# The second layer's input formed from the products, and own spectra in two halves, in a two-layer Fourier convolution kernel

### What does this kernel compute?

```python
# x: (8, 32, 512, 512) float32
def _gn(v, G=16, eps=1e-5):
    g = v.reshape(B_, G, C_ // G, H_, W_)
    m = jnp.mean(g, axis=(2, 3, 4), keepdims=True)
    s = jnp.var(g, axis=(2, 3, 4), keepdims=True)
    return ((g - m) / jnp.sqrt(s + eps)).reshape(v.shape)

def _L0_conv_ref(x, coeff_real, coeff_imag, proj):     # m1 = m2 = 32
    Wc = jnp.einsum('or,rijc->oijc', proj, coeff_real) + 1j * jnp.einsum('or,rijc->oijc', proj, coeff_imag)
    x_ft = jnp.fft.rfftn(x, axes=(-2, -1))
    out_modes = jnp.einsum('bcij,oijc->boij', x_ft[:, :, :m1, :m2], Wc[:, :m1, :m2, :])
    out_ft = out_ft.at[:, :, :m1, :m2].set(out_modes)
    return jnp.fft.irfftn(out_ft, s=(H, W), axes=(-2, -1))

def _L1_conv_ref(x, w1_real, w1_imag, w2_real, w2_imag):   # m = 12
    x_ft = jnp.fft.rfft2(x)
    lo = jnp.einsum('bixy,ioxy->boxy', x_ft[:, :, :m, :m], w1)
    hi = jnp.einsum('bixy,ioxy->boxy', x_ft[:, :, -m:, :m], w2)
    ...
    return jnp.fft.irfft2(out_ft, s=(x.shape[-2], x.shape[-1]))

x = x + _L0_conv_ref(_gn(x), ...)
x = x + _L1_conv_ref(_gn(x), ...)
```

### Which lines change?

The columns of `ym` and `sx` are ordered by frequency (2 ky + re/im), no longer by block. `added_input1` no longer multiplies the copied inverse transform `csb` by a table of ones (`add1`), but multiplies `ym` itself by the projection into 32 rows of `lin` at a time, three blocks of 128 columns for each of the arrays 0 and 1. The array 1 needs the sign of one part turned; its rows are scaled by `st1[:, 2]`, a signed copy of the scale, so that scaling takes five instructions and not two. Only the first 32 columns are still copied (`first_column`). `inverse_input0` parts 0, 1 and 2 stand elsewhere in TensorE's order, `own_spectra` is in two halves, and `own_energy` stands one group later. The third output of the second layer is transposed into `const` and not into `ym`.

```diff
-        ym = sb("ym", 512)
+        ym_wide = sb("ym", 514)
+        ym = ym_wide[:, 2:514]
-        o1w = [(turn, 0), (turn, 512), (ym, 0)]
+        o1w = [(turn, 0), (turn, 512), (const, LIN)]
...
-            def own_spectra():
-                pe.wait_ge(s_spec, 3)
-                for k in range(8):
+            def own_spectra(half):
+                if half == 0:
+                    pe.wait_ge(s_spec, 3)
+                for k in range(4 * half, 4 * half + 4):
                     nc.tensor.matmul(sx[:, 64 * k:64 * k + 64], spec[:, P * k:P * k + P], con("pick"),
                                      start=(k == 0), stop=False, skip_group_check=True)
-                nc.tensor.matmul(sx[0:32, 0:1], spec[:, 0:C], con("pick_dc"), start=False, stop=False,
-                                 skip_group_check=True).then_inc(s_xsel, 1)
+                if half:
+                    nc.tensor.matmul(sx[0:32, 0:1], spec[:, 0:C], con("pick_dc"), start=False, stop=False,
+                                     skip_group_check=True).then_inc(s_xsel, 1)
...
-            def added_input1(part):
-                if part == 0:
-                    pe.wait_ge(s_low1, 1)
-                    nc.tensor.matmul(lin[:, 0:K1 * C], con("add1", 0, P, 64), csb[0:64, 0:K1 * C], start=False,
-                                     stop=False, skip_group_check=True)
-                else:
-                    nc.tensor.matmul(lin[:, 0:C], con("add1_first", 0, P, 64), csb[0:64, 0:C], start=False, stop=False,
-                                     skip_group_check=True)
-                    nc.tensor.matmul(lin[:, 0:C], con("add1_swap", 0, P, 64), view(csb, 1, [[2, NP], [-1, 2]], 64),
-                                     start=False, stop=True, skip_group_check=True).then_inc(s_yl, 1)
+            def first_column():
+                nc.tensor.matmul(pa[0:64, 0:C], ym[:, 0:64], proj_bd[:, 0:C], start=True, stop=True)\
+                    .then_inc(s_first1, 1)
+            def added_input1():
+                for k in range(K1 // 4):
+                    for arr in range(2):
+                        lhs = view(ym, 64 * k - arr, [[1, 32]])
+                        nc.tensor.matmul(lin[32 * arr:32 * arr + 32, P * k:P * k + P], lhs, proj_bd[:, :],
+                                         start=False, stop=False, skip_group_check=True)
+            def added_first():
+                pe.wait_ge(s_low1, 1)
+                nc.tensor.matmul(lin[:, 0:C], con("add1_first", 0, P, 64), csb[0:64, 0:C], start=False, stop=False,
+                                 skip_group_check=True)
+                nc.tensor.matmul(lin[:, 0:C], con("add1_swap", 0, P, 64), view(csb, 1, [[2, NP], [-1, 2]], 64),
+                                 start=False, stop=True, skip_group_check=True).then_inc(s_yl, 1)
...
             take(2)
+            own_spectra(0)
...
-                    if (g, f) == (0, 0):
-                        own_spectra()
+                    if (g, f) == (0, 1):
+                        own_spectra(1)
                     elif (g, f) != (3, 1):
                         keep_busy(2 if (g, f) == (3, 0) else 1)
                 if g == 0:
                     own_input1()
+                if g == 1:
                     own_energy()
...
             pe.wait_ge(s_ym, 16)
+            first_column()
+            added_spectra(6, 8)
+            added_input1()
+            totals(1)
+            added_first()
             inverse_input0(0)
-            added_spectra(6, 8)
-            added_input1(0)
-            totals(1)
-            added_input1(1)
+            pe.wait_ge(s_w1, 4 * 16)
+            pe.wait_ge(s_prod, 5)
+            layer1(0)
+            layer1(1)
+            pe.wait_ge(s_low, 1)
+            layer1(2)
             inverse_input0(1)
-            inverse_input0(2)
-            pe.wait_ge(s_w1, 4 * 16)
-            pe.wait_ge(s_prod, 2)
-            for yq in range(3):
-                layer1(yq)
             for yq in range(3):
                 inverse_input1(yq)
+            inverse_input0(2)
...
-                copy(view(ym, 8 * b, [[256, 2], [64, 4], [1, 8]]), view(turned, at, [[P, 2], [40, 4], [1, 8]]))\
+                copy(view(ym, 2 * b, [[256, 2], [64, 4], [16, 4], [1, 2]]),
+                     view(turned, at, [[P, 2], [40, 4], [2, 4], [1, 2]])).then_inc(s_ym, 1)
...
-            act.wait_ge(s_cst, 1)
-            copy(csb[0:64, 0:384], pa[0:64, 0:384]).then_inc(s_low1, 1)
+            act.wait_ge(s_first1, 1)
+            copy(csb[0:64, 0:C], pa[0:64, 0:C]).then_inc(s_low1, 1)
...
-            copy(view(const, 0, [[48, K1], [4, K1], [1, 2]], 64), view(const, LIN, [[32, K1], [2, K1], [1, 2]], 64),
-                 st1[0:64, 1:2]).then_inc(s_prod, 1)
-            act.wait_ge(s_cst, 2)
-            copy(csb[0:64, 384:896], pb[0:64, 0:512]).then_inc(s_csb, 1)
-            act.wait_ge(s_cst, 3)
-            copy(csb[0:64, 896:1024], pb[0:64, 512:640]).then_inc(s_csb, 1)
+            act.wait_ge(s_r1, 1)
+            copy(view(const, 0, [[48, K1], [4, K1], [1, 2]], 32), view(const, LIN, [[32, K1], [2, K1], [1, 2]], 32),
+                 st1[0:32, 1:2]).then_inc(s_prod, 1)
+            copy(view(const, 1, [[48, K1], [4, K1]], 32, 32), view(const, LIN + 1, [[32, K1], [2, K1]], 32, 32),
+                 st1[32:64, 1:2]).then_inc(s_prod, 1)
+            act.wait_ge(s_cst, 1)
+            copy(csb[0:64, 0:384], pa[0:64, 0:384]).then_inc(s_low, 1)
...
+            act.wait_ge(s_cst, 2)
+            copy(csb[0:64, 384:896], pb[0:64, 0:512]).then_inc(s_csb, 1)
+            act.wait_ge(s_cst, 3)
+            copy(csb[0:64, 896:1024], pb[0:64, 512:640]).then_inc(s_csb, 1)
             upper_bits(0)
...
-            nc.vector.tensor_scalar(view(const, 2, [[48, K1], [4, K1], [1, 2]], 64, 64),
-                                    view(const, LIN, [[32, K1], [2, K1], [1, 2]], 64, 64), st1[64:128, 1:2], None,
+            for v in (1, 0):
+                dve.wait_ge(s_r1, 2 - v)
+                nc.vector.tensor_scalar(view(const, 2 + v, [[48, K1], [4, K1]], 64, 64),
+                                        view(const, LIN + v, [[32, K1], [2, K1]], 64, 64),
+                                        st1[64:128, 2 - v:3 - v], None, ALU.mult).then_inc(s_prod, 1)
+            nc.vector.tensor_scalar(view(const, 0, [[48, K1], [4, K1]], 32, 32),
+                                    view(const, LIN + 2, [[32, K1], [2, K1]], 32, 32), st1[32:64, 2:3], None,
                                     ALU.mult).then_inc(s_prod, 1)
...
+            pool.wait_ge(s_r1, 1)
+            nc.gpsimd.tensor_scalar(st1[:, 2:3], st1[:, 1:2], con("sign"), None, ALU.mult).then_inc(s_r1, 1)
```

More of the change, by code:

```diff
@@ L33 @@
     "mean": 1, "share": 1, "block": 4, "first_half": 1, "not_first": 1, "swap": C,
-    "pick": 2 * K0, "pick_dc": 1, "own1": P, "add1": P, "add1_first": P, "add1_swap": P, "pair_sum": P,
+    "pick": 2 * K0, "pick_dc": 1, "sign": 1, "own1": P, "add1_first": P, "add1_swap": P, "pair_sum": P,
     "row_inv": 2 * H,
@@ L92, in constants @@
             for ri in range(2):
-                put("pick", row_of(q, RE + ri, b), 8 * b + 2 * q + ri, 1)
+                put("pick", row_of(q, RE + ri, b), 2 * ky + ri, 1)
     put("pick_dc", row_of(0, RE, 0), 0, np.sqrt(0.5) - 1)
@@ L102, in conv_row @@
     def conv_row(ky, ri):
-        return 8 * (ky % 8) + 2 * (ky // 8) + ri
+        return 2 * ky + ri
     def to(arr, m, v):
-        return 32 * arr + 2 * m + v
+        return 32 * arr + 2 * m + (2 - v if arr == 1 else v)
     for m in range(K1):
@@ L110, in constants @@
             put("own1", spec_row(m, RE + v), to(0, m, v), 1)
[L111 to L121, removed]
+            put("own1", spec_row(m, RE + v), to(1, m, 1 - v), 1)
+        high = [row_of(n // 8, HIGH, n % 8) for n in (2 * m, 2 * m + 1)]
+        for v in range(2):
+            put("own1", high[v], to(2, m, v), 1)
+            put("own1", high[v], to(3, m, 1 - v), 1)
+            sign = -1 if v else 1
+            put("add1_first", conv_row(K1 - m, v), to(2, m, v), sign)
+            put("add1_first", conv_row(K1 - m, v), to(3, m, 1 - v), sign)
     put("add1_first", 1, to(0, 0, 1), -1)
-    put("add1_first", 1, to(1, 0, 0), 1)
+    put("add1_first", 1, to(1, 0, 0), -1)
+    t[:, AT["sign"]] = 1 - 2 * (part // 32 % 2)
     for arr in range(2):
@@ L140, in constants @@
             cols = slice(AT["row_inv"] + H * r + P * j, AT["row_inv"] + H * r + P * j + P)
[L141 to L144, removed]
+            for ky in range(K0):
+                t[2 * ky, cols] = re(a[ky])
+                t[2 * ky + 1, cols] = im(a[ky])
             for m in range(K1):
@@ L214, in view @@
             row = t[:].ap[0][0]
-            return bass.AP(tensor=t[:].tensor, offset=part0 * row + offset, ap=[[row, parts], *dims])
+            return bass.AP(tensor=t[:].tensor, offset=t[:].offset + part0 * row + offset, ap=[[row, parts], *dims])
         xres = sb("xres", W1_AT + W1_WIDTH)
@@ L258, in two_layers @@
         se = sb("se", 4)
```

(51 more changed lines are left out.)

### What did one profiled run look like?

How to read it: one execution, slowest core, us unless ns; L and a number is a source line. 1 busy time by engine, 2 the same in 40 slices (tenths; PEclk the granted TensorE clock), 3 DMA queues, 4 the chain that set the end, 5 groups by cost and what they waited for, 6 DMA issues and landing times.

```text
span 299.1 us, 3850 instructions; the slowest of 8 cores (293.3 to 299.1 us)
## 1 busy us (share of the span) xinstructions
PE 235.9 (79%) x1394; PEld 124.6 (42%) x1394; DVE 173.0 (58%) x272; ACT 100.6 (34%) x213; POOL 19.5 (7%) x43
## 2 busy tenths in 40 slices
PE   0369969988998889599888999999997999982000
PEld 0113424433544336475564545545554455441000
DVE  0314433344333473996424699999997999994000
ACT  1333745575467622549423121121121211210000
POOL 0000000000000000667400000000000000000000
PEclk9988979999999999759957999999999999997555
DMA  6999999999999999879999999999999999999993
GB/s 162 297 346 346 324 349 344 337 339 347 339 346 314 326 282 325 245 184 230 238 265 321 333 327 262 317 355 323 283 347 397 345 353 344 344 352 357 349 370 145
DMA packets 14210, 93.56 MB, mean 313 GB/s; under 512 B 2288, under 2 KB 2416, under 8 KB 3568
## 3 DMA queue, kind: packets, MB, share of 16 engines
q1 hardware_dynamic: 9296, 59.77, 64.1%
q10 hardware_dynamic: 4896, 33.56, 32.1%
HBM read 59.76 MB, written 33.55 MB: 312 GB/s over the span
## 4 chain that ended last, share of the span: by engine, by line
DMA 23%; PE 18%; DVE 18%; issue 17%; SPq 12%; ACT 2%; ACTq 0%; DVEq 0%
DMA xres<-in_x_dram 23%; DVE xres L1044 15%; SPq L423 11%; PE pa L539 3%; PE pa L471 3%; PE pb L597 2%; DVE gs L1036 2%; PE m L571 1%; PE m L597 1%; PE pb L636 1%; PE pb L523 1%; ACT gs L756 1%; PE t L625 1%; DVE const L1044 1%; PE pa L636 1%
## 5 line engine op out<-in xcount | busy, mean ns | idle before, releaser
L471 PE MATMUL pa<-xres,const 128*64 128x512 f32 x256 | 67.9, 648 | 23.2 <-DMA xres<-in_x_dram 23.2
L922 DVE SCALAR_TENSOR_TENSOR junk_d<-xres 128x1024 bf16<-128x1024 f32 x34 | 41.7, 1225 | 71.0 <-DMA xres<-in_x_dram 70.3
L756 ACT ACTIVATE gs<-pb 128x512 fp32r<-128x512 f32 x32 | 19.4, 608 | 85.1 <-PE m L690 30.9
L471 PEld LDWEIGHTS pa<-xres,const 128*64 128x64 f32 x256 | 18.1, 146 | 49.7 <-issue 49.3
L675 PE MATMUL pb<-spec,zall 112*32 112x512 f32 x256 | 35.7, 631 | 0.7 <-issue 0.7
L765 ACT ACTIVATE junk_a<-xres 128x1024 bf16<-128x1024 f32 x30 | 31.6, 1054 | 7.1 <-DMA xres<-in_x_dram 6.6
L1044 DVE TENSOR_TENSOR xres<-t,xres 128x512 f32<-128x512 f32 x42 | 26.9, 682 | 1.2 <-PE t L690 0.9
L1044 DVE TENSOR_TENSOR xres<-m,xres 128x512 f32<-128x512 f32 x42 | 26.9, 682 | 0.3
L1044 DVE TENSOR_TENSOR xres<-pa,xres 128x512 f32<-128x512 f32 x40 | 25.6, 682 | 0.3
L1036 DVE TENSOR_TENSOR gs<-pb,gs 64x512 fp32r<-64x512 f32 x32 | 22.2, 695 | 4.5 <-ACT gs L756 3.6
L974 DVE STREAM_TRANSPOSE xres<-xres 128x1024 f32<-128x1024 f32 x16 | 18.7, 1215 | 5.7 <-DMA xres<-n_L_conv_coeff_imag_dram 3.2
(11 more groups left out here) (129 smaller groups left out, 210.3 us busy)
## 6 DMA issues: line engine op xcount, KB each, us to landing
xres<-in_x_dram SPq DMA_DIRECT2D x43, 1024.0 KB, 32.1
out_dram<-xres ACTq DMA_DIRECT2D x29, 1024.0 KB, 29.5
xres<-n_L_conv_coeff_real_dram SPq DMA_DIRECT2D x24, 128.0 KB, 15.5
xres<-n_L_conv_coeff_imag_dram SPq DMA_DIRECT2D x16, 128.0 KB, 16.1
xres<-n_L_conv_coeff_imag_dram SPq DMA_DIRECT2D x8, 256.0 KB, 5.2
out_dram<-xres ACTq DMA_DIRECT2D x4, 512.0 KB, 8.2
xres<-in_L_conv_w_real_dram SPq DMA_DIRECT2D x2, 576.0 KB, 8.8
xres<-in_L_conv_w_imag_dram SPq DMA_DIRECT2D x2, 576.0 KB, 13.3
```

Of the source, the lines that this page charges most:

```text
L471: return nc.tensor.matmul(fa[s % 2][64 * i:64 * i + 64, :], con("row_dft", 64 * j, 64), xres[:, at:at + W], start=(j == 0), stop=(j == NJ ...
L756: return nc.scalar.activation(dst, src, ACT.Copy, scale=scale)
L922: nc.vector.scalar_tensor_tensor(junk_d[:, :].bitcast(BF16), xs, 1.0, xs, ALU.mult, ALU.mult, accum_out=sq[:, col:col + 1]).then_inc(s_sqd, 1)
```

### How fast was the old version?

| what | value |
|---|---|
| time, median of 3 runs | 300.6 us (299.76 to 300.79) |
| profiled execution, its own time | 301.22 us |
| its span, slowest core (core 6) | 299.1 us; the cores 293.3 to 299.1 us |
| mean granted TensorE clock, core 6 | 0.912 |
| TensorE busy | 235.9 us (79%) |
| VectorE busy | 173.0 us (58%) |
| ScalarE busy | 100.6 us (34%) |
| DMA moved | 93.56 MB, mean 313 GB/s |

### What was expected?

Bounds: the serial middle of TensorE and small ScalarE and VectorE steps, then full DMA queues. Gains of 1.7 and 0.5 us less 0.6 make 1.6 us at the first store, about 1.3 kept: 299.3 us, range 297.4 to 301.2.

### Did it help?

The edit saved 0.61% of the run time.

| what | before | changed |
|---|---|---|
| median of 12 runs | 300.78 us | 298.59 us |
| lowest to highest | 298.9 to 302.64 us | 297.42 to 300.8 us |
| profiled execution, its own time | 301.22 us | 298.33 us |
| its span, slowest core | 299.1 us | 296.4 us |

The ratio to the kernel before is 0.9939 (95% interval 0.9916 to 0.9963): faster by 0.61%, or 1.8 us (1.1 to 2.5) of 300.8 us. The difference of the medians, 2.2 us, lies within that interval.

The account below looks back on a forecast made before the run.

Parts of the forecast that it names:

- Full DMA queues set the end: From about 170 us on the DMA engines are full; an earlier middle pays only as far as it closes traffic gaps.
- The two gaps that the forecast named: DMA traffic in the middle stage: share 0.52 from 124.6 to 127 us and 0.72 from 164 to 166 us.
- the discount: At the end: of 1.6 us gained at the first store, full DMA queues let about 1.3 us be kept.
- Own spectra in halves bring 0.5 us at the end of the mixes: Before the first mix: half of 3.68 us of TensorE moves into 2.97 us of idle time, gaining some 0.5 us.
- the forecast's way to a slower kernel: Six products not overlapping, scaling delayed by the second half, layer one at low clock: 301.6 us; slower given 0.19.
- The second layer's input is ready 1.4 us sooner: After the mixes: six products cost about 1.5 us if pairs overlap, input 1.4 us sooner; otherwise 3.1 us, 0.2 us later.
- Layer one starts as soon as its scaled pieces are ready: At layer one: 2.39 us of inverse products no longer stand ahead; it starts perhaps 1.7 us sooner.
- 0.6 us is given back behind layer one: Behind layer one: the displaced inverse products come back, mostly beside the transposes, costing 0.6 us.
- front term: Before the mixes end: own spectra in halves, some 0.5 us sooner.
- layer-one term: From the mixes to layer one's start: perhaps 1.7 us sooner.
- repayment of 0.6 us: Behind layer one: 0.6 us lost to the displaced inverse products.

### Why was the prediction right, and where its terms were off?

The forecast was 299.3 us and a chance of 0.51 of a gain over 0.3%; measured were 298.59 us and a gain of 0.61% (interval 0.37% to 0.84%). The direction and the mechanism held, several terms did not.

**Main cause.** The change shortens the serial middle stage, from the transpose of the spectra to the first add, by 1.78 us (means of eight cores in one profile each), and the time falls by 1.8 us, since an earlier middle feeds the DMA queues sooner. About 0.8 us of it comes before the mixes end and about 0.9 us on the way from there to layer one. With the own spectra put back in one piece the kernel took 0.9976 of the time of before; with nothing but their halving, 0.9972; with all, 0.9939. Each part alone was measured at the edge of its interval, their sum agrees with the whole. The stages show the parts more clearly: the mixes ended 27.1 to 27.5 us after the transpose of the spectra in five kernels with the halves, and at 28.3 and 28.5 us in two without; from there to the second layer's input it took 3.9 to 4.3 us in five kernels that form it from the products, and 5.4 and 4.8 us in two that form it from the copy. That 1.78 and 1.8 us agree so closely is in part luck: with the halving alone the profile had the first add 1.60 us sooner, and the time fell by only 0.8 us.

**Full DMA queues set the end, so an earlier middle pays by the gaps it closes: right.** Holding back only the reloads, with the first add unmoved, cost 3.3 us. Holding back only the adds by 5.35 us cost 3.5 us, with 3.2 us of new gaps in the traffic. Neither delay was paid at its own length: in both runs the price was near the traffic that went missing (at 0.35 MB per us, 3.1 us of it by 200 us with the adds held; 2.9 us by 170 us and still 2.3 us by 200 us with the reloads held). In the kernel before, the eight cores' mean idle of the DMA engines between 122.5 and 170 us was 1.86 us, in the changed one 1.11 us; in the same stretch the changed kernel's lead in data moved grew from 0.14 to 0.65 MB, and these 0.51 MB are 1.5 us at 0.35 MB per us. Counted in idle share alone the gain would look like 0.75 us; the rest is traffic that ran faster while the share read about 1. The two gaps that the forecast named, shares of 0.52 at 125 us and of 0.72 at 164 us, were the slowest core's: over eight cores the shares were 0.85 and 0.89. The second closed (1.02), the first did not (0.78); what closed instead stood at 131 to 134 us (0.78 before, 1.01 after).

**Of 1.6 us at the first store the full queues would leave 1.3: the discount was not seen.** The first add came 1.78 us sooner and the time fell by 1.8 us. The interval (1.1 to 2.5 us) would also allow 1.3.

**Own spectra in halves bring 0.5 us at the end of the mixes: too small.** The mixes ended 0.80 us sooner in the changed kernel, 1.18 us with the halving alone, and 0.25 us later than before when it alone was undone. On the slowest core one piece of 3.68 us became two of 1.10 us, because both ran at the full clock: the first came before the fall, and the low stretch ended ahead of the second. The second took 1.10 us on all eight cores. The first took 1.1 to 1.2 us on six of them and 1.9 and 2.0 us on two, where the clock had already fallen; it stands in idle time. On the slowest core the granted clock was 0.76 from 122 to 124.6 us and then 0.50 (1.2 GHz) to beyond 131 us in the kernel before, after 2.97 us of TensorE idling; in the changed kernel, after 1.50 us of idling, these windows read:

```profile
122.00:124.60 2.60, 1.09 (x12) 0.99 (x16) 2.60 (x3) 1.28 (x4) 2.26 (x5) 0.79 0.93 256
124.60:127.00 2.40, 2.29 (x33) 1.49 (x34) 2.40 (x3) 1.95 (x5) 2.04 (x5) 0.50 0.34 115
127.00:131.00 4.00, 4.00 (x38) 2.11 (x39) 4.00 (x5) 0.00 (x0) 3.41 (x7) 0.58 0.85 213
131.00:134.00 3.00, 2.23 (x26) 1.29 (x25) 2.14 (x5) 2.11 (x6) 1.50 (x3) 1.00 0.97 219
```

The end of the mixes goes with the end of this low stretch. With the own spectra whole again in the changed kernel, the stretch ended 11.1 to 14.2 us after the start of the transpose of the spectra and the mixes 27.9 to 29.4 us after it, in the same order on all eight cores; in the kernel before the order was the same on six. In the changed kernel it was 6.3 to 8.7 us and 26.8 to 27.8 us, not in strict order. How much of the 0.80 us is the clock and how much the products moved into idle time, the runs do not separate.

ScalarE's energy, which waits for the second piece, did come later, 9.9 us after the start of that transpose on core 2 against 8.7 us on core 6 before. But the next pair of mixes began at 11.5 us and not at 12.8, so this delay, the first part of the forecast's way to a slower kernel, did not reach the path. Of its other two parts, six input products that do not overlap did not occur, and the displaced products ran at the full clock.

**The second layer's input is ready 1.4 us sooner if the six products overlap in pairs: right at the low clock, too large as a mean.** The six products into 32 rows overlap in pairs: they took 1.50 us, where three into 64 rows took 1.54. Where the clock fell early on this path, five cores of the kernel before took 5.9 to 6.1 us from the mixes to the input, and seven of the changed kernel 4.3 to 4.8 us. But at the full clock there is less to save: core 0 of the kernel before took 3.98 us, core 1 of the changed one 3.10. The mean fell by 1.03 us, and which cores keep the full clock differs between single profiles.

**Layer one starts as soon as its scaled pieces are ready, perhaps 1.7 us sooner in all: mechanism right, size off.** From the transpose of the input to layer one it is 2.36 us, against 2.24 before, so nothing is gained there beyond the input's 1.03 us: 0.91 us in all. Layer one waits for the scaled input. On ScalarE two pieces of the scaling take 1.12 us, to 155.79 us on core 2 of the changed kernel, where layer one started at 155.93 us; one piece took 0.55 us on core 6 of the kernel before:

```profile
156.88 0.55 ACT L756 ACTIVATE const<-const,st 64x288 f32<-64x288 f32 x1 [3.60 <-POOL st L1091]
```

So the scaling filled the room that the inverse products left. The new order was still needed: with all inverse products put back ahead of layer one the stage took 3.36 us and the first add came 0.77 us later. The time rose by 0.6 us, within the noise of the two.

**0.6 us is given back behind layer one, where the inverse products now stand: wrong.** From layer one to the first add it is 9.74 us against 9.81. The displaced products ran at the full clock there (0.76 us for five passes) beside the last transpose on VectorE, and the stage did not grow.

So the sum came out by luck: a front term 0.3 us too small, a layer-one term of 1.7 us where 0.91 were measured, and a repayment of 0.6 us that never came nearly cancel. 1.6 us were forecast at the first store, 1.78 measured.

### What carries over to other kernels?

When a stage of small serial steps stands between two passes that fill the DMA queues, price a change by the gaps that it opens or closes in the traffic: of a hold of 5.35 us on the adds, some 2 us were free and the rest cost its full length, and reloads of which the first were issued some 10 us late cost 3.3 us, though the first add had not moved. Before moving work off TensorE's path, look at what will hold the next step instead: here the scaling split in five took up what the reordering had freed, and without the reordering most of the shorter path would have been lost. Work moved into an idle stretch can bring more than was expected of it: here the low stretch behind it was shorter as well.

### What did the runs show of the hardware?

**How long the low clock lasted changed with the order.** Read in windows of half a microsecond, the first low stretch of the middle stage lasted 10.2 us on seven cores of the kernel before and 13.7 us on one. In the changed kernel it lasted 6.8 us on all eight, with the halving alone too, and with the own spectra whole again 10.2 or 13.7 us on all. It is no fixed rule: in the three other kernels with the halves (adds held, reloads held, inverse products first), 19 cores had 6.8 us and five 10.2 us. In the kernel before TensorE was busy without a break from 127 to 134 us on core 6, and the clock was still 0.57 on average from 131 to 134 us. The Trainium skill (TensorE: Matmul & The Clock Gate, What's actually happening) calls the throttled state the default, from which activity releases the array. The trace agrees as to the two levels and to the fall behind idle time; what made the release later before the change the runs do not show.

**Some cores escape the second low stretch.** It begins after the mixes, where TensorE waits for the copies to `ym`, and lasts 6.8 or 10.2 us on most cores, 3.4 us on some. One core of the kernel before had none, nor had four with the halving alone and two with the inverse products first. Which cores these are follows no rule that the runs show, and single profiles of a stage of this kind differ by up to 2 us for that reason.

**The next limit is in sight.** On core 1 of the changed kernel, the quickest to reach the input (turn at 149.45 us), layer one waited for the last weights and not for any engine:

```profile
153.29 1.57 PE L670 MATMUL m<-xres,const 128*32 128x192 f32 x16 [3.08 <-DMA xres<-in_L_conv_w_imag_dram]
```

A still shorter path to the input would gain nothing on such a core. An earlier load of these weights was not tried.

**A full DMA share says little of the rate.** In the changed kernel the cores moved 238 to 260 GB/s from 134 to 146 us, at shares of 1.01 to 1.06, while coefficients, weights and the first reloads were in flight; core 2 moved 354 GB/s from 260 to 290 us at a share of 1.01, when stores drained. What moved at these low rates was not taken apart.
